# Attention-FFN kernel on eight cores: two of five fills of the value product taken in fp32 instead of three bf16 products

## The chip, the cores and the metric

One Trainium2 chip. The kernel is one program that runs on all eight NeuronCores at once, each on its own 512 tokens, with no traffic between the cores. The metric is the device time in microseconds (us) of the slowest core.

## The reference

x is 4 batches of 1024 tokens of width 256, the context 77 keys of width 256 for each batch. One layer is computed:

```python
x = x + xattn(layernorm(x), ctx)            # 16 heads of 16, softmax over 77 keys, output projection
x = x + ffn(layernorm(x))                   # 256 -> 1024 -> 256, exact gelu
# ffn's two matrices and their inputs are block-quantised: blocks of 32 share the
# exponent of their largest magnitude, mantissas are rounded to 3 bits
weights = softmax(Q K^T / 4)
attn    = weights V                          # 'bhqk,bhkd->bhqd'
```

The part that changes is the last line, the product of the softmax's exponentials with the values. It is computed unnormalised, with a column of ones in V that gives the row sums.

## The kernel before

**Tiling.** A core has 512 tokens in four tiles t of 128, and two halves u of two tiles each (t // 2). The 77 keys of the 16 heads are packed as 10 units of 128 rows per half: per group g of 8 heads one unit with the 13 last keys of all 8 heads (j = 0), and four units with the first 64 keys of two heads each (j = 1 to 4). Two units make a fill f = 0..4, so a half has five fills. For a fill TensorE writes 512 columns of scores into one PSUM bank (`scores`, four bf16 products a unit: high and low parts of Q and K, and the subtraction of the maximum), ScalarE takes the exponential into `prob` in fp32 (`exp`, L785), and VectorE computes the low part `p_lo` = prob minus its upper 16 bits, in bf16 (`p_low`, L970). `pv(t, f)` then multiplies for each unit of the fill the high part with the values' high part, the high part with the values' low part, and the low part with the values' high part (L491, L492, L493). The exponentials are the stationary operand (128 x 128), the values the moving one: 34 columns for j > 0 (two heads of 16 and two columns of ones), 136 for j = 0. The result of a tile is one PSUM bank, PV0 + t % 2. `v_main` is the fp32 tile of values from which the two parts `vm_part` were made; it stays in SBUF.

**What follows.** When `pv(t, 4)` is through, VectorE takes the reciprocal of the row sums (`reciprocal_sums`, L983) and scales (`normalise`, L988, writes `attn`). TensorE transposes `attn` (`attn_transpose`, L504), ScalarE copies it, TensorE projects it (`wo_project`, L512 and L514, fp32), VectorE adds the residual (`residual1`, L995) and takes the statistics of the second layer norm (L999, L1003, L1007). GpSimd takes the root (`root2`, L267). Then come the quantised input `xq` (by GpSimd for tiles 0 and 1, L333 and L335, by VectorE for tiles 2 and 3, L1031 and L1036), its transposes (`xq_transpose`, L543), the two FFN products and the output's residual (L1095) with four stores on SyncE's queue.

**The FFN's weights** are quantised meanwhile: VectorE takes block maxima and exponents (`weight_block_max` L939, `weight_scale` L1051, `weight_magnitudes` L943), GpSimd adds and subtracts in quarters (`round_weights`, L323 and L326), TensorE transposes them (`weight_transpose`, L527).

**What sets the order.** Each engine's program is written out by hand as a list of calls, and engines wait for one another on semaphores that count: `s_exp` counts exponentials, `s_plo` low parts, `s_pv` finished tiles, `s_attn` normalised tiles. `pv` of the first tile of a half (t = 0 and 2) waits for the low part of its fill; the second tile follows on TensorE and needs no wait of its own. On TensorE the stretch of interest runs: scores(1, 3), pv(0, 3), scores(1, 4), pv(0, 4), pv(1, 0) to pv(1, 3), scores(1, 5), pv(1, 4), scores(1, 6), scores(1, 7), attn_transpose(0), scores(1, 8), scores(1, 9), pv(2, 0), attn_transpose(1), wo_project(0), pv(2, 1) to pv(2, 3), weight_transpose(0, 0), pv(2, 4), wo_project(1), pv(3, 0), pv(3, 1), attn_transpose(2), pv(3, 2) to pv(3, 4), weight_transpose(0, 1). In scores(u, n), n is the unit; in `weight_transpose(n, f)` and the other weight calls the first number is the matrix. On VectorE, p_low(1, 0) stands behind weight_scale(1, 1), and normalise(1), p_low(1, 2) to p_low(1, 4), residual1(0) follow one another; the block of the change in `_(dve)` shows it.

Of the kernel before, what the change touches and what calls it, by code (L numbers as in the profile page):

```python
# [29 lines left out]
BF16 = mybir.dt.bfloat16  # L30
# [4 lines left out]
P = 128  # L35
# [5 lines left out]
HALF = 2 * P  # L41
NH = TOK // HALF
# [7 lines left out]
UNITS = G * (1 + GH // 2)  # L50
# [11 lines left out]
TINY = 2.0 ** -126  # L62
EXPONENT, HALF_BIT = 0x7F800000, 0x00400000
M_BITS = 3
DVE_X = [2, 3]
POOL_BLOCKS = [24, 24, 24, 16]
POW_F32 = 2.0 ** (23 - 1 - M_BITS + 1)
POW_BF16 = 2.0 ** (7 - M_BITS)
assert 0 < REST <= SLOT and GH * SLOT == P and HB * SUB == P
# [11 lines left out]
def xattn_ffn(nc, x, ctx, wk, wq, wv, wo, bias, row_bias, w_fc, w_proj, const32, const16, fold16, select, out):  # L81
    es = ExitStack()
    with es:
        def sb(name, shape, dt=F32):
            return es.enter_context(nc.sbuf_tensor(name, shape, dt))
# [28 lines left out]
        v_main = sb("v_main", [P, PAIRS, VW])  # L114
# [22 lines left out]
        prob = sb("prob", [P, NH, UNITS, HALF])  # L137

        p_hi = prob[:, :, :, :].rearrange("p u n k -> p (u n k)").bitcast(BF16).rearrange("p (u n k two) -> p u n k two", u=NH, n=UNITS, two=2)[:, :, :, :, 1]
        p_lo = sb("p_lo", [P, NH, UNITS, HALF], BF16)  # L140
        rsum = sb("rsum", [P, NT, H])
        attn = sb("attn", [P, NT, D])
        attnT = sb("attnT", [P, NT, G, P])
# [47 lines left out]
        s_sc, s_exp, s_plo, s_pv = (sem(n) for n in ("scores_done", "exp_done", "p_lo_ready", "pv_done"))  # L191
# [188 lines left out]
        def _(pe):  # L380
            mm, transpose = nc.tensor.matmul, nc.tensor.transpose
# [90 lines left out]
            def pv(t, f):  # L472

                u = t // 2
                if t % 2 == 0:
                    pe.wait_ge(s_plo, 5 * u + f + 1)
                if f == 0:
                    pe.wait_ge((s_vm, s_vr)[t] if t < 2 else s_attn, 2 if t < 2 else t - 1)
                if t == 0 and f == 0:
                    for ready in (s_vhm, s_vhr, s_vlm, s_vlr):  # L480
                        pe.wait_ge(ready, 1)
                rows = slice((t % 2) * P, (t % 2 + 1) * P)
                bank = ps[:, PV0 + t % 2, 0:PAIRS * VW].rearrange("p (j c) -> p j c", c=VW)
                for n in (2 * f, 2 * f + 1):
                    g, j = n // 5, n % 5
                    hi, lo = p_hi[:, u, n, rows], p_lo[:, u, n, rows]
                    if j == 0:
                        dst, values = bank[:, 4 * g:4 * g + 4, :], [v[:, g, :, :] for v in vr_part]
                    else:
                        dst, values = bank[:, 4 * g + j - 1, :], [v[:, 4 * g + j - 1, :] for v in vm_part]  # L490
                    mm(dst, hi, values[0], start=(n == 0), stop=False, skip_group_check=True)  # L491
                    mm(dst, hi, values[1], start=False, stop=False, skip_group_check=True)  # L492
                    i = mm(dst, lo, values[0], start=False, stop=(j > 0), skip_group_check=True)  # L493
                if f == UNITS // 2 - 1:
                    i.then_inc(s_pv, 1)
# [429 lines left out]
        def _(dve):  # L925
# [41 lines left out]
            def p_low(u, f):  # L967
                dve.wait_ge(s_exp, 5 * u + f + 1)
                units = slice(2 * f, 2 * f + 2)
                v.tensor_tensor(p_lo[:, u, units, :], prob[:, u, units, :], p_hi[:, u, units, :], ALU.subtract).then_inc(s_plo, 1)  # L970
# [173 lines left out]
            maxima(1, 7)  # L1144
            p_low(0, 2)
            weight_block_max(1, 0)
            p_low(0, 3)
            weight_scale(1, 0)
            p_low(0, 4)
            weight_magnitudes(1, 0)  # L1150
            weight_block_max(1, 1)
            reciprocal_sums(0)
# [4 lines left out]
            reciprocal_sums(1)  # L1157
            p_low(1, 1)
            normalise(1)
            for f in range(2, 5):  # L1160
                p_low(1, f)
            residual1(0)
            ln2_stats(0)
            ln2_moments(0)
# [129 lines left out]
```

## Time and profile before

| | |
|---|---|
| Time, median of 3 runs | 71.81 us (71.39 to 72.04) |
| The profiled execution, its own time | 71.07 us |
| Span of its slowest core (core 7), first to last instruction | 69.5 us |
| Spans of the eight cores | 66.6 to 69.5 us |
| Busy in the span: TensorE matmul / weight load | 54.7 / 37.0 us |
| Busy in the span: VectorE / ScalarE / GpSimd | 55.9 / 36.5 / 40.6 us |

The time is measured around the whole execution, the span from the slowest core's first instruction to its last: 1.6 us lie outside it. Busy times are sums over the whole span; which engine holds up the others changes from stage to stage. PE is TensorE's matmuls, PEld its weight loads, DVE VectorE, ACT ScalarE, POOL GpSimd. A matmul's recorded duration holds the time until its last result is out, and the next one starts before that; what a stream of matmuls costs is the distance from start to start.

### The profile page before, as it was taken

The numbers are of one execution on the slowest core, as the hardware profiler recorded it, in microseconds if no ns is written. First come the engines' busy times: TensorE is split into PE (matmuls) and PEld (weight loads), VectorE is DVE, ScalarE is ACT, GpSimd is POOL, SyncE is SP. The second block draws the span as 40 slices with busy tenths as digits, with TensorE's granted clock in tenths as the row PEclk, the third lists the DMA queues.
The fourth block names the chain that finished last, engine by engine and source line by source line (L and its number), as shares of the span: only waits on it lengthen the run. The fifth ranks groups of instructions, "written<-read, shape, count | busy, mean of one in ns | idle before, by whom it ended". The sixth has DMA issues, their size and how long they took to land.

```text
span 69.5 us, 1705 instructions; the slowest of 8 cores (66.6 to 69.5 us)
## 1 busy us (share of the span) xinstructions
PE 54.7 (79%) x479; PEld 37.0 (53%) x479; DVE 55.9 (80%) x130; ACT 36.5 (53%) x76; POOL 40.6 (58%) x58
## 2 busy tenths in 40 slices
PE   0999749688699979797949947897898939895940
PEld 0333238346467957585928736784554214783820
DVE  2801573999996999999999998797899999999130
ACT  0070216554228753356064826689895919965900
POOL 5200224979629999975889970899861445673000
PEclk9999999999999999999999999999999999999998
DMA  0497999610069000000000000000000000002222
GB/s 0 60 181 189 294 310 352 260 53 0 5 156 434 28 5 0 0 0 5 9 0 0 0 0 0 0 9 0 0 5 0 0 0 0 0 9 75 75 75 75
DMA packets 2744, 4.63 MB, mean 67 GB/s; under 512 B 658, under 2 KB 1568, under 8 KB 2608
## 3 DMA queue, kind: packets, MB, share of 16 engines
q1 hardware_dynamic: 2132, 4.31, 19.7%
q10 hardware_dynamic: 604, 0.23, 2.1%
q8 instruction: 4, 0.07, 0.4%
q14 instruction: 4, 0.03, 0.2%
HBM read 4.00 MB, written 0.52 MB: 65 GB/s over the span
## 4 chain that ended last, share of the span: by engine, by line
PE 32%; DVE 27%; issue 16%; DMA 8%; POOL 7%; ACT 5%; DVEq 1%; POOLq 0%; ACTq 0%
DMA x_in<-x 8%; DVE p_lo L970 6%; PE ps L413 6%; PE ps L441 4%; DVE neg_max L977 3%; PE ps L607 3%; POOL rstd L267 2%; DVE h_mag L939 2%; DVE xq L1036 2%; DVE hq L225 2%; PE ps L560 2%; DVE w_mag L939 2%; DVE w_mag L943 2%; PE ps L570 1%; ACT hid L806 1%
## 5 line engine op out<-in xcount | busy, mean ns | idle before, releaser
L970 DVE TENSOR_TENSOR p_lo<-prob 128x512 bf16<-128x512 f32 x10 | 10.6, 1074 | 0.0
L267 POOL TENSOR_TENSOR rstd<-mv,neg_half 128x1 f32<-128x1 f32 (+1 forms) x6 | 3.9, 650 | 10.8 <-DVE mv L960 8.2
L785 ACT ACTIVATE prob<-ps 128x512 f32<-128x512 f32 x10 | 6.0, 598 | 5.7 <-PE ps L468 5.4
L225 POOL TENSOR_TENSOR hq<-hid,h_mag 128x768 bf16<-128x768 f32 (+1 forms) x4 | 5.5, 1372 | 5.1 <-DVE h_mag L943 5.1
L387 PE MATMUL ps<-idle 128*128 128x512 bf16 x16 | 6.4, 588 | 1.9 <-DVE idle L1108 1.9
L977 DVE TENSOR_REDUCE neg_max<-ps 128x4 bf16<-128x308 f32 x16 | 6.7, 464 | 0.5 <-PE ps L441 0.5
L441 PE MATMUL ps<-kb_hi,q_hi 128*128 128x256 bf16 (+1 forms) x32 | 4.3, 232 | 1.9 <-DVE neg_max L977 1.0
L323 POOL TENSOR_TENSOR wf_nat<-wf_nat,w_mag 128x512 f32<-128x512 f32 x4 | 4.6, 1157 | 1.9 <-DVE w_mag L943 1.9
L326 POOL TENSOR_TENSOR wp_q<-wp_nat,w_mag 128x512 bf16<-128x512 f32 x4 | 5.3, 1320 | 0.6
L491 PE MATMUL ps<-vm_part,prob 128*128 128x34 bf16 x32 | 4.0, 178 | 1.9 <-DVE p_lo L970 1.9
L465 PE MATMUL ps<-q_hi,kb_hi 128*128 128x256 bf16 x20 | 5.4, 271 | 0.0
L828 ACT ACTIVATE hqT<-ps 128x512 bf16<-128x512 bf16 x8 | 4.7, 601 | 1.4 <-PE ps L595 1.4
L468 PE MATMUL ps<-maxT,sel 128*128 128x256 bf16 x20 | 5.4, 272 | 0.0
L467 PE MATMUL ps<-q_hi,kb_lo 128*128 128x256 bf16 x20 | 5.4, 272 | 0.0
L466 PE MATMUL ps<-q_lo,kb_hi 128*128 128x256 bf16 x20 | 5.4, 272 | 0.0
L323 POOL TENSOR_TENSOR wp_nat<-wp_nat,w_mag 128x512 f32<-128x512 f32 x4 | 4.6, 1158 | 1.0 <-DVE w_mag L943 1.0
L939 DVE TENSOR_REDUCE h_mag<-hid 128x16 f32<-128x512 f32 x8 | 5.2, 675 | 0.0
L326 POOL TENSOR_TENSOR wf_q<-wf_nat,w_mag 128x512 bf16<-128x512 f32 x4 | 4.7, 1163 | 0.9 <-POOL wf_nat L323 0.5
L387 PEld LDWEIGHTS ps<-idle 128*128 128x128 bf16 x16 | 2.1, 138 | 5.7 <-issue 5.7
L806 ACT ACTIVATE hid<-ps 128x512 f32<-128x512 f32 x8 | 4.7, 602 | 0.9 <-PE ps L560 0.9
L560 PE MATMUL ps<-wfT,xqT 128*128 128x512 bf16 x16 | 4.8, 378 | 0.0
L607 PE MATMUL ps<-wpT,hqT 128*128 128x256 bf16 x32 | 4.6, 272 | 0.0
(134 smaller groups left out, 163.7 us busy)
## 6 DMA issues: line engine op xcount, KB each, us to landing
wf_nat<-w_fc SPq DMA_DIRECT2D x2, 512.0 KB, 9.8
wp_nat<-w_proj SPq DMA_DIRECT2D x1, 1024.0 KB, 4.9
x_in<-x SPq DMA_DIRECT2D x2, 256.0 KB, 6.3
out<-y SPq DMA_DIRECT2D x4, 128.0 KB, 1.8
wkT<-wk SPq DMA_DIRECT2D x1, 256.0 KB, 6.1
wqT<-wq SPq DMA_DIRECT2D x1, 256.0 KB, 8.7
wvT<-wv SPq DMA_DIRECT2D x1, 256.0 KB, 9.0
woT<-wo SPq DMA_DIRECT2D x1, 256.0 KB, 9.9
```

What stands on the lines that cost most here:

```text
L225: return engine.tensor_tensor(hq[:, t, cols].rearrange("p (b k) -> p b k", k=BLK), hid[:, t, cols].rearrange("p (b k) -> p b k", k=BLK), h ...
L323: g.tensor_tensor(w, w, m, ALU.add).then_inc(s_wadd, 1)
L326: g.tensor_tensor(dst, w, m, ALU.subtract).then_inc(s_wq, 1)
L387: mm(ps[:, PV0, :], idle[:, 0:P], idle[:, :], start=True, stop=True)
L441: last = mm(dst[:, :, keys], q_hi[:, c // 2, tok(2 * u + i)], k[:, 4 * (c % 2):4 * (c % 2) + 4, :], start=True, stop=True)
L465: mm(dst, kb_hi[:, g, cols], q_hi[:, g, half(u)], start=True, stop=False)
L560: i = mm(dst, xqT[:, t, k, :], wfT[:, k, cols], start=False, stop=(k == KC - 1))
L607: i = mm(dst, hqT[:, t, m, :], wpT[:, m, :], start=False, stop=(m == MC - 1))
L785: a(prob[:, u, 2 * f:2 * f + 2, :].rearrange("p a n -> p (a n)"), ps[:, SC0 + (5 * u + f) % 2, :], ACT.Exp, scale=DH ** -0.5).then_inc(s_e ...
L939: return v.tensor_reduce(dst, src.rearrange("p (b k) -> p b k", k=BLK), AX.X, ALU.max, apply_absolute_value=True)
L970: v.tensor_tensor(p_lo[:, u, units, :], prob[:, u, units, :], p_hi[:, u, units, :], ALU.subtract).then_inc(s_plo, 1)
L977: v.tensor_reduce(neg_max[:, 2 * u + i, 4 * c:4 * c + 4], ps[:, max_bank(u, s), 0:4 * KEYS].rearrange("p (h k) -> p h k", h=4), AX.X, ALU. ...
```

## The change

A constant SPLIT = 3 is added. Fills 0 to 2 of each half are as before. In fills 3 and 4 (units 6 to 9, all with j > 0) `pv` issues one product per unit: the whole fp32 exponentials as the stationary operand, the fp32 values `v_main` as the moving one, accumulated in the same bank. The low parts of these fills are not computed: four calls of p_low go, six stay, and the tile p_lo shrinks from ten units a half to six. For fills 3 and 4 the first tile of a half waits for the exponential of the fill in place of its low part.

```diff
@@ -62,6 +62,7 @@
 M_BITS = 3
+SPLIT = 3
 DVE_X = [2, 3]
@@ -137,7 +138,7 @@
-        p_lo = sb("p_lo", [P, NH, UNITS, HALF], BF16)
+        p_lo = sb("p_lo", [P, NH, 2 * SPLIT, HALF], BF16)
@@ -472,8 +473,10 @@
                 u = t // 2
-                if t % 2 == 0:
-                    pe.wait_ge(s_plo, 5 * u + f + 1)
+                if t % 2 == 0 and f < SPLIT:
+                    pe.wait_ge(s_plo, SPLIT * u + f + 1)
+                elif t % 2 == 0:
+                    pe.wait_ge(s_exp, 5 * u + f + 1)
@@ -483,6 +486,10 @@
                 for n in (2 * f, 2 * f + 1):
                     g, j = n // 5, n % 5
+                    if f >= SPLIT:
+                        dst, values = bank[:, 4 * g + j - 1, :], v_main[:, 4 * g + j - 1, :]
+                        i = mm(dst, prob[:, u, n, rows], values, start=False, stop=True, skip_group_check=True)
+                        continue
                     hi, lo = p_hi[:, u, n, rows], p_lo[:, u, n, rows]
@@ -1144,9 +1151,7 @@
             p_low(0, 2)
             weight_block_max(1, 0)
-            p_low(0, 3)
             weight_scale(1, 0)
-            p_low(0, 4)
             weight_magnitudes(1, 0)
@@ -1157,8 +1162,7 @@
             p_low(1, 1)
             normalise(1)
-            for f in range(2, 5):
-                p_low(1, f)
+            p_low(1, 2)
             residual1(0)
```

On TensorE, around pv(2, 3), weight_transpose(0, 0) and pv(2, 4), the order before was (MATMUL rows; wf_q are the transposes of the quantised weights, p_lo_ready counts low parts):

```order
L491 MATMUL ps<-vm_part,prob 128x34 [waits p_lo_ready]
L492 MATMUL ps<-vm_part,prob 128x34
L493 MATMUL ps<-vm_part,p_lo 128x34
...
L527 MATMUL ps<-c,wf_q 128x128 [waits weights_quantised]
L527 MATMUL ps<-c,wf_q 128x128 x7
L491 MATMUL ps<-vm_part,prob 128x34 [waits p_lo_ready]
```

and at the same place in the changed kernel (its lines stand 7 further on from there):

```order
L491 MATMUL ps<-v_main,prob 128x34 [waits exp_done]
L491 MATMUL ps<-v_main,prob 128x34
L534 MATMUL ps<-c,wf_q 128x128 [waits weights_quantised]
L534 MATMUL ps<-c,wf_q 128x128 x7
L491 MATMUL ps<-v_main,prob 128x34 [waits exp_done]
```

Six products of a fill have become two, and the wait is for ScalarE's exponential. On VectorE, from reciprocal_sums(1) on, before (rsum is the reciprocal, attn the normalised tile, x the residual):

```order
L983 RECIPROCAL rsum<-ps 128x16 [waits pv_done]
L970 TENSOR_TENSOR p_lo<-prob 128x512 [waits exp_done]
L988 TENSOR_TENSOR attn<-ps,rsum 128x256 [waits dve_step]
L970 TENSOR_TENSOR p_lo<-prob 128x512 [waits exp_done] x3
L995 TENSOR_TENSOR x<-ps,x_in 128x256 [waits wo_done]
```

and now:

```order
L990 RECIPROCAL rsum<-ps 128x16 [waits pv_done]
L977 TENSOR_TENSOR p_lo<-prob 128x512 [waits exp_done]
L995 TENSOR_TENSOR attn<-ps,rsum 128x256 [waits dve_step]
L977 TENSOR_TENSOR p_lo<-prob 128x512 [waits exp_done]
L1002 TENSOR_TENSOR x<-ps,x_in 128x256 [waits wo_done]
```

Two of the three low parts ahead of the residual of tile 0 are gone. The orders of ScalarE, GpSimd and SyncE are the same.

## Rows read from the trace of the kernel before

**Rows 1.** The page: busy times of the engines over the span, and the granted clock.
```profile
PE 54.7 (79%) x479; PEld 37.0 (53%) x479; DVE 55.9 (80%) x130; ACT 36.5 (53%) x76; POOL 40.6 (58%) x58
...
PEclk9999999999999999999999999999999999999998
```
**Rows 2.** The chain that ended last, 40 to 49 us: start us, us, what.
```profile
40.48 1.53 DVE p_lo L970
42.01 0.34 DVE x L995
...
43.57 0.57 POOL rstd L267
...
48.76 0.27 PE ps L543 x2
```
**Rows 3.** PE's timeline, 31.8 to 45 us: start us, us, instruction [idle before <-releaser].
```profile
31.80 0.18 PE L491 MATMUL ps<-vm_part,prob 128*128 128x34 bf16 x1
...
32.99 0.18 PE L491 MATMUL ps<-vm_part,prob 128*128 128x34 bf16 x1 [0.44 <-DVE p_lo L970]
...
35.30 0.27 PE L468 MATMUL ps<-maxT,sel 128*128 128x256 bf16 x1
36.49 0.41 PE L504 MATMUL ps<-c,attn 128*128 128x128 f32 x2 [0.92 <-DVE attn L988]
...
37.84 0.18 PE L493 MATMUL ps<-vm_part,p_lo 128*128 128x34 bf16 x1
38.12 0.41 PE L504 MATMUL ps<-c,attn 128*128 128x128 f32 x2
...
39.35 0.18 PE L491 MATMUL ps<-vm_part,prob 128*128 128x34 bf16 x1
39.38 0.18 PE L492 MATMUL ps<-vm_part,prob 128*128 128x34 bf16 x1
...
40.70 0.18 PE L491 MATMUL ps<-vm_part,prob 128*128 128x34 bf16 x1 [0.79 <-DVE p_lo L970]
...
42.16 0.18 PE L491 MATMUL ps<-vm_part,prob 128*128 128x34 bf16 x1 [0.70 <-DVE p_lo L970]
...
44.12 0.41 PE L504 MATMUL ps<-c,attn 128*128 128x128 f32 x2 [0.28 <-DVE attn L988]
...
44.93 0.61 PE L527 MATMUL ps<-c,wf_q 128*128 128x128 bf16 x8
```
**Rows 4.** Timeline of PEld and PE, 10.1 to 13.3 us: the fp32 products (columns as above).
```profile
10.19 0.97 PEld L394 LDWEIGHTS ps<-ctxT,wkT 128*128 128x128 f32 x8
10.22 1.09 PE L394 MATMUL ps<-ctxT,wkT 128*128 128x77 f32 x8
11.33 1.97 PE L413 MATMUL ps<-xnT,wqT 128*128 128x256 f32 x8
```
**Rows 5.** Timelines of DVE, ACT and POOL, 30 to 46 us (columns as above).
```profile
30.63 0.68 DVE L970 TENSOR_TENSOR p_lo<-prob 128x512 bf16<-128x512 f32 x1
...
35.82 0.41 DVE L988 TENSOR_TENSOR attn<-ps,rsum 128x256 f32<-128x256 f32 x1
...
37.90 4.11 DVE L970 TENSOR_TENSOR p_lo<-prob 128x512 bf16<-128x512 f32 x3
...
45.19 0.26 DVE L983 RECIPROCAL rsum<-ps 128x16 f32<-128x16 f32 x1 [0.17 <-PE ps L493]
...
37.87 0.60 ACT L785 ACTIVATE prob<-ps 128x512 f32<-128x512 f32 x1 [0.49 <-PE ps L468]
...
38.52 1.49 POOL L323 TENSOR_TENSOR wp_nat<-wp_nat,w_mag 128x512 f32<-128x512 f32 x1
40.15 1.31 POOL L326 TENSOR_TENSOR wp_q<-wp_nat,w_mag 128x512 bf16<-128x512 f32 x1
43.57 0.56 POOL L267 TENSOR_TENSOR rstd<-mv,neg_half 128x1 f32<-128x1 f32 x1 [2.10 <-DVE mv L1007]
```
**Rows 6.** Busy us by stretch: PE, PEld, DVE, ACT, POOL, clock, DMA share, GB/s.
```profile
39.30:42.30 3.00, 1.51 (x33) 1.17 (x32) 3.00 (x3) 1.76 (x2) 2.02 (x2) 1.00 0.00 0
...
49.70:57.00 7.30, 5.86 (x32) 2.64 (x32) 6.95 (x19) 5.24 (x11) 3.57 (x5) 1.00 0.00 1
57.00:64.00 7.00, 5.88 (x56) 4.16 (x55) 6.76 (x19) 5.50 (x15) 4.01 (x3) 1.00 0.07 21
```

## The prediction

> **What bounds the kernel now.** I read the page first: DVE (55.9 us) and PE (54.7 us) are both busy four fifths of the span, so sums over the span don't say which of them a change must relieve [rows 1]. Next came the chain that ended last. Between 40 and 49 us it runs through the last low part p_low(1, 4), which ends at 42.01, the residual of tile 0, the root on POOL at 43.57, and reaches the first transposes of xq on PE at 48.76 [rows 2]. Then I read the stage of the change engine by engine. I call the stretch from the first product of pv(0, 3) at 31.80 to the first transpose of weight_transpose(0, 1) at 44.93 the attention stretch: 13.13 us on PE [rows 3]. In it PE waits five times for DVE, three times for a low part and twice for a normalised tile. The rows show 0.44, 0.92, 0.79, 0.70 and 0.28 us, 3.13 us together, counted from the modelled end of the matmul before. From start to start each gap is some 0.16 us longer: the matmul at 35.30 would be followed 0.11 us later by the next one of a stream, at 35.41, and that comes at 36.49, which is 1.08 us for the 0.92 of the row. So 3.13 + 5 x 0.16 = 3.93 us. Between 37.84 and 38.12 there is a further gap of 0.28 - 0.03 = 0.25 us ahead of attn_transpose(1), behind which normalise(1) is late too. Together PE stands still for 4.2 us of the 13.1, and its work in the stretch is 8.9 us. DVE is the engine without a pause there: 3.00 of 3.00 us in the stretch from 39.30, with three instructions in it [rows 6]. Behind the attention stretch DVE stays nearly full, 6.95 of 7.30 us and 6.76 of 7.00 us [rows 6], in a fixed order; a start that comes earlier there is carried on.
>
> **What goes on DVE.** Four low parts. Those of half 0 cost some 0.6 us each (recorded 0.68 at 30.63, of which the next instruction overlaps a little). Those of half 1 cost far more: three take 4.11 us [rows 5], and the last one alone 1.53 from 40.48 to 42.01 [rows 2], though each handles the same 128 x 512. POOL's L323 and L326 run beside them, and they are drawn out as well: 1.49 at 38.52 [rows 5]. DVE and POOL take turns here. I take two of the three as 4.11 x 2/3 = 2.7 to 2 x 1.53 = 3.1 us. In all DVE loses 1.2 + 2.9 = 4.1 us of work, of which 2.9 lie right ahead of residual1(0).
>
> The Trainium skill, "SBUF — State Buffer", section "SBUF: two separate sides", has a rule for this: a VectorE operation with two SBUF inputs and a GpSimd operation that reads SBUF share a port pair as an exclusive lock, and the second to start is blocked until the first ends. The rows agree as far as they go (0.6 us alone, 1.53 beside L323). By the rule, removing a low part also gives POOL back what it waited, and the low part left, p_low(1, 2), stays long. A sum that took each low part as 0.6 us would put the relief ahead of residual1(0) at 1.2 us in place of 2.9.
>
> **What comes on PE.** 4 tiles x 2 fills x 2 units = 16 fp32 products in place of 48 bf16 ones. A bf16 product of 34 columns costs 25 to 29 ns from start to start (39.35, 39.38), so three are 78 ns. The trace has no fp32 product of 34 columns. The nearest is the projection of the keys with 77 columns [rows 4]: four products leave eight weight loads and eight matmuls, so one product is two passes. The eight loads take 0.97 us to the end of the last, which lasts 0.19; (0.97 - 0.19) / 7 = 111 ns a pass. The matmuls give (1.09 - 0.28) / 7 = 116 ns with the first gap, which is longer. With 256 columns it is (1.97 - 0.38) / 7 = 227 ns. 77 and 256 columns are not in proportion to 116 and 227, so at 77 columns it is the load of 128 x 128 fp32 that sets the pace, not the columns, and 34 columns can't be cheaper by their number while that load stays. I take 112 ns a pass, 224 ns a product. The bounds: below, 78 ns, no dearer than the three products replaced, if the load hid wholly; above, 2 x 227 = 454 ns, the row of 256 columns. The value is that of 77 columns, the nearer row in every respect (one small moving operand behind a full load, accumulated in one bank).
>
> So each product adds 224 - 78 = 146 ns, a fill of a tile 0.29 us, all sixteen 2.34 us (bounds 0 and 6.0 us).
>
> The Trainium skill, "TensorE: Matmul & The Clock Gate", section "LDWEIGHTS (loading the stationary operand)", puts a weight load at its columns over 1.2, 107 ns for 128, and its section "Weight-path perf modes" keeps the fast load from fp32 operands. That rule speaks against this change: the dear part of a product with 34 columns is its stationary operand, and the change makes just that the slow one. By 107 ns a pass the sum would be 16 x (214 - 78) = 2.2 us instead of 2.34.
>
> **The sum.** With the low parts gone, does any of PE's six gaps stay? Going through in PE's order: pv(0, 3) starts at 31.80 as before (the exponential of fill 3 is long there) and ends 0.29 later; scores(1, 4) follows; pv(0, 4) no longer waits, starts 0.3 earlier and ends where it did, so reciprocal_sums(0) comes no later. pv(1, 3) and pv(1, 4) add 0.29 each, and attn_transpose(0) is reached at 35.41 + 0.58 = 35.99. It needs normalise(0), which stood at 35.82 to 36.23 [rows 5]; DVE has lost 1.2 us of work ahead of it, and even after waiting for pv(0, 4) it should be done at about 35.4. PE doesn't wait, and is 0.5 us ahead there. attn_transpose(1) is then reached at about 37.4, and normalise(1) should end at about 37.2. wo_project(0) ends near 38.6; pv(2, 2) needs p_low(1, 2), which I get at about 38.5: 0.1 to 0.3 us of slack. pv(2, 3) and pv(2, 4) need exponentials: fill 3 of half 1 is long there, and the last, at 37.87 + 0.60 before [rows 5], comes half a microsecond earlier, some 2 us ahead of its use at 40.0. attn_transpose(2) and pv(3, f) find their tile. So in the sum all gaps close and PE becomes the bound: 8.93 + 2.34 = 11.27 us for the stretch instead of 13.13, which is 1.86 us less. DVE alone could come 3 us earlier to residual1(0) (about 38.9 for 42.01), but then stops for PE ahead of reciprocal_sums(2) and (3). The latter, at 45.19 before with 0.17 us of idle time [rows 5], is the point at which the gain is handed on: 1.8 us earlier. POOL stood idle for 2.10 us ahead of its root at 43.57 [rows 5], so its last weights and round_x(0) follow: L323 and L326 end by about 40.6 for 41.46, the root starts at about 41.1, and the transposes of xq come near 46.9 for 48.76. From there the order and the durations are those of before, on all engines, the same 1.9 us earlier. ScalarE has no more to do: its table load and copies move with PE. The DMAs of the inputs are long through; the stores at the end go with their tiles. The shrunk tile p_lo costs and saves no time.
>
> Profiled execution: 71.07 - 1.86 = 69.2 us, 2.6% less. Its 71.07 us lies below the median of the runs, 71.81; the same 2.6% of the median gives 69.9 us, which I take.
>
> **The rivals.**
> - Cheap product. If the fp32 load hides wholly, the 16 products cost no more than the 48, and PE could gain all 4.2 us. DVE then bounds: it gains 2.9 us ahead of residual1(0) and is nearly full behind it. The time is 71.07 - 2.9 = 68.2, of the median 68.9. For it: nothing in the rows. Against it: 111 ns a pass at 77 columns. Near it stands a rule of the Trainium skill, "FP8 and Floating Point Precision", section "TensorE Precision Notes": true fp32 is four passes through the array, and four passes at the 25 ns of a bf16 product would be 100 ns; the trace shows two records a product, at 111.
> - Gaps that stay. DVE still has the low parts of fills 0 to 2, and its slack ahead of normalise(0), normalise(1) and p_low(1, 2) is a few tenths, in a stretch where POOL draws single instructions out by 0.9 us. If the gaps ahead of attn_transpose(0) and (1) stay at 1.08 + 0.25 us, the gain is 4.17 - 1.33 - 2.34 = 0.5: 70.6, of the median 71.3, within what can't be told from no change.
> - Loss behind the stretch. The FFN's DVE instructions meet POOL's in another phase; one or two more that are drawn out by 0.4 to 0.9 us take the gain to about 1.0: 70.1, of the median 70.8.
> - Slower: TensorE's clock. The granted clock is 1.00 throughout, the low share comes only when PE's work is over [rows 1, 6]. The changed stretch holds sixteen products in which the array gets 34 columns in 112 ns. If the clock fell to its lower level, 1.2 GHz, between 38 and 45 us, the columns there would take twice the time. PE's stream without loads that are slow anyway is some 4.5 us of that, so +4.5 - 1.9 = +2.6: 73.7. It decides from a fall of 2 us of such stream on. Against it: at 10.2 to 11.3 us the same kind of product ran at the full clock, and before the change PE worked only 1.51 of 3.00 us from 39.30 on at clock 1.00; now it is fuller there [rows 4, 6]. A product at the upper bound (454 ns) ends on the same side: 6.0 - 4.2 = 1.8 us slower, by the rows of 77 columns excluded.
> - That the change does not do what it says: the order shows the products and waits in their place, so this has no chance of its own.
>
> **How the numbers follow.** The forecast 0.60 (its own range 69.2 to 70.5); loss behind the stretch 0.12; cheap product 0.07; gaps that stay 0.15; slower 0.06. A measurement of this kernel tells about 1% (0.7 us) from no change. Faster by over 1% are the forecast, the loss behind and the cheap product, 0.79; within 1% the gaps that stay, 0.15; slower 0.06. The range reaches from the cheap product to the gaps that stay, 68.8 to 71.5 us, and leaves out the slower case and the edges.
>
> **What would show it.** Right: L491 on v_main has 32 records (two a product) with starts 112 ns apart; the low parts are six; from pv(0, 3) to weight_transpose(0, 1) PE needs about 11.3 us with no wait over 0.2; DVE waits for PE ahead of the reciprocals of tiles 2 and 3, which it didn't; the transposes of xq come 1.9 us earlier; residual1(0) 3 us. Wrong: starts 25 or 220 ns apart; a wait of PE for attn or p_lo of over 0.5 us; a clock below 1.00 ahead of the last stretch; POOL or DVE rows behind 45 us that are drawn out where they weren't.

## The result, and the profile after

The changed kernel takes 68.89 us (median of 4 runs, 68.74 to 70.25) for 71.93 us before (median of 4, 71.39 to 73.37): ratio 0.964, 95% interval 0.959 to 0.969. 69.9 us were predicted. Some executions of any of these kernels fall into a slower state, in which cores of one die show a lower granted clock; every ratio here leaves them out and compares with the kernel before run on the same occasion, so it need not be the quotient of two medians. The profiled execution took 68.74 us for 71.07, 3.3% less; the forecast had 2.6%.

The page of the changed kernel, slowest core (core 3); the last row is the chain that ended last, by engine:

```profile
span 67.2 us, 1665 instructions; the slowest of 8 cores (64.5 to 67.2 us)
...
PE 55.2 (82%) x463; PEld 39.8 (59%) x463; DVE 51.2 (76%) x126; ACT 36.0 (54%) x76; POOL 38.8 (58%) x58
...
PEclk9999999559999999999999999999999999999999
...
PE 58%; DVE 13%; issue 9%; DMA 9%; ACT 4%; POOL 1%; DVEq 0%; ACTq 0%; POOLq 0%
```

PE's busy time is 0.5 us more and DVE's is 4.7 us less [rows 1]; the chain now runs mostly through PE (58% of the span, 32% before). The clock row shows one fall, in the eighth and ninth slice, 12 to 15 us, long ahead of the change; more on it at the end.

PE's timeline of the changed kernel, core 3 (start us, us, instruction; L491 is now the fp32 product, L511 the transposes of attn, L534 those of the weights, L550 those of xq):

```profile
31.62 0.53 PE L491 MATMUL ps<-v_main,prob 128*128 128x34 f32 x4
31.99 0.28 PE L466 MATMUL ps<-q_hi,kb_hi 128*128 128x256 bf16 x1
...
32.43 0.53 PE L491 MATMUL ps<-v_main,prob 128*128 128x34 f32 x4
...
35.55 0.38 PE L511 MATMUL ps<-c,attn 128*128 128x128 f32 x2
...
36.53 0.27 PE L469 MATMUL ps<-maxT,sel 128*128 128x256 bf16 x1
37.12 0.41 PE L511 MATMUL ps<-c,attn 128*128 128x128 f32 x2
...
38.74 0.58 PE L491 MATMUL ps<-v_main,prob 128*128 128x34 f32 x4
39.16 0.61 PE L534 MATMUL ps<-c,wf_q 128*128 128x128 bf16 x8
39.61 0.58 PE L491 MATMUL ps<-v_main,prob 128*128 128x34 f32 x4
...
42.78 0.61 PE L534 MATMUL ps<-c,wf_q 128*128 128x128 bf16 x8
...
46.27 0.27 PE L550 MATMUL ps<-c,xq 128*128 128x128 bf16 x2
```

No row here has a wait in brackets, where the kernel before had five [rows 3]. The attention stretch runs from 31.62 to 42.78, 11.16 us for 13.13; from there to the transposes of xq it is 3.49 us for 3.83 [rows 2, 3].

All records of the line of the fp32 products:

```profile
L491 PEld LDWEIGHTS ps<-v_main,prob x32: 188/192/192, 31.5 to 42.6; 128*128 128x128 f32 x32
L491 PE MATMUL ps<-v_main,prob x32: 197/277/278, 31.6 to 42.7; 128*128 128x34 f32 x32
```

Two passes a product, and the load lasts 192 ns as at the keys' projection. A run of eight passes, pv(3, 3) and pv(3, 4), starts at 41.92 and the next matmul at 42.78: 108 ns a pass. A run of four behind a long bf16 matmul is cheaper: the next matmul comes 0.37 us after its start (31.62 to 31.99), not 4 x 0.112 = 0.45. There the second pass starts 31 ns behind the first and the others 112 ns apart; behind a short matmul the first gap is 81 ns.

DVE and POOL of the changed kernel, core 3:

```profile
33.28 1.53 DVE L977 TENSOR_TENSOR p_lo<-prob 128x512 bf16<-128x512 f32 x1
...
34.82 0.41 DVE L995 TENSOR_TENSOR attn<-ps,rsum 128x256 f32<-128x256 f32 x1
...
36.56 0.41 DVE L995 TENSOR_TENSOR attn<-ps,rsum 128x256 f32<-128x256 f32 x1
36.89 1.20 DVE L977 TENSOR_TENSOR p_lo<-prob 128x512 bf16<-128x512 f32 x1
38.61 0.42 DVE L1002 TENSOR_TENSOR x<-ps,x_in 128x256 f32<-128x256 f32 x1 [0.52 <-PE ps L521]
...
40.30 0.26 DVE L990 RECIPROCAL rsum<-ps 128x16 f32<-128x16 f32 x1 [0.45 <-PE ps L491]
...
43.05 0.26 DVE L990 RECIPROCAL rsum<-ps 128x16 f32<-128x16 f32 x1 [0.54 <-PE ps L491]
...
33.21 1.05 POOL L327 TENSOR_TENSOR wp_q<-wp_nat,w_mag 128x512 bf16<-128x512 f32 x1
...
40.72 0.56 POOL L268 TENSOR_TENSOR rstd<-mv,neg_half 128x1 f32<-128x1 f32 x1 [0.54 <-DVE mv L1014]
```

DVE, which had no pause here [rows 6], now waits for PE three times. The low part at 33.28 is p_low(1, 0): it starts 0.07 us behind L327 of POOL and ends half a microsecond after that one's end at 34.26. POOL's wait ahead of its root is 0.54 us for 2.10 [rows 5]. In the kernel before, core 7, the same low part started together with L326 and was first:

```profile
34.27 0.69 DVE L970 TENSOR_TENSOR p_lo<-prob 128x512 bf16<-128x512 f32 x1
34.88 1.03 DVE L943 TENSOR_SCALAR w_mag<-w_mag 128x32 int32<-128x32 int32 x1
...
34.27 1.60 POOL L326 TENSOR_TENSOR wp_q<-wp_nat,w_mag 128x512 bf16<-128x512 f32 x1
```

There L326 was drawn out, and so was VectorE's next instruction, L943, of 32 elements a partition. From the start of the low part to that of normalise(0) it is 1.55 us before (34.27 to 35.82) and 1.54 now (33.28 to 34.82): who is first changed, and VectorE lost nothing by it here.

**One clock for all runs.** The eight cores of a profile differ by up to 4 us in when their first projection of Q starts (8.6 to 12.8 us in e7_fill4_only) and by up to 2 us from there to the scores, so times are hard to compare below 1%. From the start of the last matmul of scores(0, 9) on, the cores agree within a few hundredths in most stages; the medians hide the exceptions, which are cores 1 and 7 of e1_all_low_parts, cores 2 and 3 of e6_half0_only (aT(0) at 7.2) and a choice in the FFN that falls differently from core to core (below). The table gives, for each kernel, how many us after that matmul the named instruction starts, the median of its eight cores in one profiled execution (differences of the timeline's starts). aT is the first matmul of attn_transpose, wT(0, 1) the first transpose of the stretch's end, xqT the first transpose of xq, y(0) the first residual2.

| kernel | aT(0) | aT(1) | residual1(0) | wT(0, 1) | xqT(0) | y(0) | end |
|---|---|---|---|---|---|---|---|
| before | 7.01 | 8.65 | 12.46 | 15.45 | 19.29 | 32.53 | 40.12 |
| changed | 6.25 | 7.82 | 9.31 | 13.48 | 16.97 | 30.35 | 37.93 |
| e1_all_low_parts | 7.11 | 8.65 | 12.46 | 16.01 | 19.50 | 32.79 | 40.40 |
| e2_no_low_part | 6.12 | 7.75 | 9.24 | 12.15 | 16.08 | 28.94 | 36.57 |
| e3_products_twice | 8.04 | 9.39 | 10.89 | 16.85 | 20.33 | 33.25 | 40.89 |
| e4_eight_columns | 6.23 | 7.82 | 9.31 | 13.47 | 16.94 | 30.33 | 37.89 |
| e5_half1_only | 7.01 | 8.65 | 10.14 | 14.31 | 17.80 | 30.81 | 38.39 |
| e6_half0_only | 6.27 | 7.82 | 11.63 | 14.62 | 18.45 | 31.42 | 38.98 |
| e7_fill4_only | 6.67 | 8.30 | 10.65 | 14.38 | 17.87 | 30.89 | 38.44 |
| e8_fills_2_to_4 | 6.48 | 7.82 | 9.32 | 13.88 | 17.37 | 30.21 | 37.78 |
| e9_between | 6.13 | 7.77 | 9.86 | 13.46 | 17.16 | 30.09 | 37.66 |
| e10_between_scores | 5.90 | 8.03 | 9.49 | 13.22 | 16.78 | 29.63 | 37.19 |
| e11_exponent_first | 6.28 | 7.82 | 9.31 | 13.48 | 16.97 | 30.11 | 37.69 |
| e12_between_scores_again | 5.89 | 8.02 | 9.49 | 13.21 | 16.78 | 29.63 | 37.19 |

Before against changed: 2.19 us. Of them 1.97 arise in the attention stretch and 0.35 from there to the transposes of xq; the FFN up to y(0) takes 13.38 for 13.24 us, which gives 0.14 back. Of the 2.33 us between the two profiled executions, the slowest cores (3 now, 7 before) show 2.15 behind that matmul; the rest lies ahead of it, between the first projection of Q and the scores (17.91 us now, 18.15 before), where nothing was changed. The ratio's 3.6% of 71.93 us is 2.6 us; the 0.4 us over the trace's 2.19 is within what single executions scatter.

### The profile page after: what moved, and what is told of

The parts are those of the page before. It is cut to its first block, busy times and chain, and to the rows that moved or that the text cites. A ratio compares the mean times of both kernels' runs of the same rounds, so it can differ in the third digit from the quotient of the medians.

```text
span 67.2 us, 1665 instructions; the slowest of 8 cores (64.5 to 67.2 us)
## 1 busy us (share of the span) xinstructions
PE 55.2 (82%) x463; PEld 39.8 (59%) x463; DVE 51.2 (76%) x126; ACT 36.0 (54%) x76; POOL 38.8 (58%) x58
## 4 chain that ended last, share of the span: by engine, by line
PE 58%; DVE 13%; issue 9%; DMA 9%; ACT 4%; POOL 1%; DVEq 0%; ACTq 0%; POOLq 0%
DMA x_in<-x 9%; PE ps L414 8%; PE ps L521 5%; PE ps L491 5%; PE ps L442 4%; PE ps L534 3%; PE ps L466 3%; PE ps L614 3%; DVE h_mag L946 2%; PE ps L468 2%; PE ps L469 2%; PE ps L467 2%; DVE xq L1043 2%; DVE hq L226 2%; PE ps L567 2%
## 5 line engine op out<-in xcount | busy, mean ns | idle before, releaser
L977 DVE TENSOR_TENSOR p_lo<-prob 128x512 bf16<-128x512 f32 x6 | 7.2, 1193 | 0.0
L388 PE MATMUL ps<-idle 128*128 128x512 bf16 x16 | 5.0, 478 | 1.9 <-DVE idle L1115 1.9
L414 PE MATMUL ps<-xnT,wqT 128*128 128x256 f32 x16 | 5.8, 516 | 0.0
L327 POOL TENSOR_TENSOR wf_q<-wf_nat,w_mag 128x512 bf16<-128x512 f32 x4 | 4.5, 1114 | 0.9 <-POOL wf_nat L324 0.5
L327 POOL TENSOR_TENSOR wp_q<-wp_nat,w_mag 128x512 bf16<-128x512 f32 x4 | 4.5, 1114 | 0.6
L780 ACT ACTIVATE q_hi<-ps,b_in 128x256 bf16<-128x256 f32 x4 | 1.9, 476 | 5.1 <-PE ps L414 5.1
## 6 DMA issues: line engine op xcount, KB each, us to landing
woT<-wo SPq DMA_DIRECT2D x1, 256.0 KB, 10.1
```

Source lines behind the costliest of these rows:

```text
L327: g.tensor_tensor(dst, w, m, ALU.subtract).then_inc(s_wq, 1)
L414: i = mm(ps[:, Q0 + n, 0:HALF], wqT[:, k, n * P:(n + 1) * P], xnT[:, k, half(u)], start=(k == 0), stop=(k == KC - 1))
```

## The experiments

**The products without the relief.**

> The changed kernel with all ten low parts computed again at their old places on VectorE; the four of fills 3 and 4 are read by nobody (the low-part tile has its old size). My theory: the gain comes from VectorE's work that goes, and TensorE's fp32 passes are a cost that it pays for. Then VectorE reaches residual1(0) as late as in the kernel before, the fp32 products of pv(3, 3) and pv(3, 4) add 0.55 us in front of the reciprocal of tile 3, and the time is 0 to 0.7 us over the kernel before (ratio 1.00 to 1.01). Rival: the gain comes from TensorE's wait being for the exponential and no longer for the low part, the work on VectorE being immaterial: then it is as fast as the changed kernel, ratio 0.96 to 0.97.

```diff
+            p_low(0, 3)        # behind weight_block_max(1, 0)
+            p_low(0, 4)        # behind weight_scale(1, 0)
...
-            p_low(1, 2)
+            for f in range(2, 5):
+                p_low(1, f)
```

Measured: 73.86 us, ratio 1.022 (1.012 to 1.033), above the expected 1.00 to 1.01; in the table the end comes 0.28 us later than before, within what was expected. DVE on core 5, and PE's wait there:

```profile
35.38 4.11 DVE L978 TENSOR_TENSOR p_lo<-prob 128x512 bf16<-128x512 f32 x3
39.41 0.41 DVE L1003 TENSOR_TENSOR x<-ps,x_in 128x256 f32<-128x256 f32 x1
...
41.60 0.41 PE L512 MATMUL ps<-c,attn 128*128 128x128 f32 x2 [1.54 <-DVE attn L996]
```

Three low parts in 4.11 us as before [rows 5], residual1(0) at 12.46 as before, and PE, no longer waiting for a low part, waits longer for the normalised tile. The rival, that the wait for the exponential makes the gain, has fallen: the gain is DVE's work that went.

The time over the expected one goes with the clock of single cores, which the median of the table hides. Core 1, the slowest in all four runs with a mean granted clock of 0.929 to 0.953, has its second fall of the profiled execution at 47.4 us, 0.7 us behind the start of wT(0, 1); core 7 has one at 43.6 us, 0.6 us ahead of it. Core 1 and then core 7 (columns as in [rows 6]):

```profile
47.50:50.80 3.30, 3.30 (x16) 2.71 (x16) 2.12 (x10) 2.07 (x4) 2.34 (x5) 0.50 0.02 5
...
43.60:46.90 3.30, 3.30 (x17) 2.88 (x17) 1.23 (x6) 1.43 (x2) 2.50 (x5) 0.50 0.02 5
```

In the table's measure core 1 ends at 41.66 and core 7 at 42.12, where the median is 40.40: 3.4 us at 1.2 GHz cost them 1.3 and 1.7 us, nearly all of it ahead of the transposes of xq. Ahead of the falls PE had been busy for 2.45 of 4.00 us (core 1, from 43.0) and 1.85 of 3.40 us (core 7, from 40.0), at a granted clock of 1.00. Where the falls of the other runs lay is not on record. So it is the table's 0.28, and not this kernel's time, that tells what the fp32 products cost here.

**The relief without the price.**

> The changed kernel with fills 3 and 4 multiplied by two bf16 products (high part with both parts of the values) in place of the one fp32 product; the product of the low part is left out of the computation. This gives VectorE's relief without the slow weight loads. My theory: TensorE is the bound from pv(0, 3) to the transposes of xq, so this is faster than the changed kernel by most of 16 x (0.20 - 0.05) = 2.4 us, until VectorE bounds: I expect 1.0 to 1.8 us less than the changed kernel, ratio to the kernel before 0.94 to 0.95. Rival: VectorE bounds in the changed kernel already, and the fp32 loads are hidden: no more than 0.3 us less than the changed kernel, ratio 0.96.

```diff
-                        i = mm(dst, prob[:, u, n, rows], values, start=False, ...)
+                        for k in range(2):
+                            i = mm(dst, p_hi[:, u, n, rows], vm_part[k][:, 4 * g + j - 1, :], ...)
```

Measured: 67.73 us, ratio 0.936 (0.928 to 0.944) for the 0.94 to 0.95 expected; the end is 1.36 us ahead of the changed kernel's, wT(0, 1) 1.33 us. PE of this run, core 0:

```profile
35.92 0.41 PE L512 MATMUL ps<-c,attn 128*128 128x128 f32 x2 [0.79 <-DVE attn L996]
...
45.89 0.27 PE L551 MATMUL ps<-c,xq 128*128 128x128 bf16 x2 [0.30 <-POOL xq L336]
```

As expected: with cheap products PE waits for DVE at aT(0) and for POOL at the transposes of xq. So in the changed kernel PE is the bound, and the fp32 products cost 1.3 us net of what DVE would let through, against a kernel that also leaves the low part's product out.

**Twice the products, and fewer columns.**

> The changed kernel with each of the 16 fp32 products issued twice (its part of the sum is counted double). If TensorE is the bound of the stretch and a further product costs its two loads, 16 x 0.224 = 3.6 us more than the changed kernel, of which the stretch to weight_transpose(0, 1) shows it all: about 72.3 us, ratio to the kernel before 1.01. Rival (loads hidden or TensorE not the bound): under 1 us more, ratio below 0.98.

> The changed kernel with the fp32 products cut to 8 of their 34 columns (26 columns a product are left out of the computation). If the weight load sets the pace, starts within a product stay 111 to 112 ns apart and the time is the changed kernel's within 0.3 us. If columns set it (34 x 4 passes), starts come closer and TensorE's stretch loses over 0.5 us.

```diff
+                        for k in range(2):      # e3: the product issued twice
...
-                        dst, values = bank[:, 4 * g + j - 1, :], v_main[:, 4 * g + j - 1, :]
+                        dst, values = bank[:, 4 * g + j - 1, 0:8], v_main[:, 4 * g + j - 1, 0:8]   # e4
```

The lines of the products in e3 (core 7) and in e4 (core 5), each fence one kernel:

```profile
L492 PEld LDWEIGHTS ps<-v_main,prob x64: 188/192/192, 33.0 to 47.5; 128*128 128x128 f32 x64
L492 PE MATMUL ps<-v_main,prob x64: 197/278/278, 33.1 to 47.5; 128*128 128x34 f32 x64
```

```profile
L491 PEld LDWEIGHTS ps<-v_main,prob x32: 188/192/192, 31.4 to 42.5; 128*128 128x128 f32 x32
L491 PE MATMUL ps<-v_main,prob x32: 175/256/256, 31.5 to 42.6; 128*128 128x8 f32 x32
```

e3: 73.08 us, ratio 0.996 (0.988 to 1.003) for the 1.01 expected. In the table wT(0, 1) is 3.37 us later, or 211 ns for each further product (3.6 us and 224 ns were expected), and the end 2.96 us; PE is the bound, and the FFN stage took 0.46 us less there, which is a matter of its own (below). e4: a single run, 68.64 us, and the table's row is the changed kernel's within 0.04 us at every point. A quarter of the columns changes the recorded duration from 277 to 256 ns and not the pace, so the columns do not set it. That the load of the 128 x 128 fp32 operand does is what is left: in the changed kernel the loads of a run start 108 to 112 ns apart throughout, also where the first two passes start 31 ns apart. No run changed the size of the load.

**Where on the way the gain arises.**

> The fp32 products in half 1 alone; half 0 has its ten bf16 products' parts and the low parts p_low(0, 3) and p_low(0, 4) back at their old places. My theory: in half 0 the change gains about 0.75 us by the first transpose of attn (VectorE comes to normalise(0) earlier) and its price on TensorE lies in waits. So this kernel should have attn_transpose(0) where the kernel before has it (7.0 us behind the start of scores(0, 9), for 6.25 in the changed kernel) and the rest of the changed kernel: 0.5 to 0.8 us slower than the changed kernel. Rival: only the low parts of half 1 matter (1.5 us each beside POOL), and half 0's fp32 products are pure cost: as fast as the changed kernel or up to 0.9 us faster.

> The fp32 products in half 0 alone; half 1 with bf16 products and all its low parts. My theory: residual1(0) again stands behind three low parts that take turns with POOL, so most of the gain is gone; 0.5 to 0.9 us less than the kernel before, 1.3 to 1.7 us more than the changed kernel. Rival (only half 1 matters): as slow as the kernel before, within 0.2 us in the trace.

> Only the last fill of each half in fp32 (8 products), p_low(0, 3) and p_low(1, 3) back. TensorE has 0.8 to 1.0 us less work than in the changed kernel, VectorE 0.6 + 1.5 us more. If TensorE is the only bound of the changed kernel's stretch, this is faster by up to 0.9 us. My theory: pv(2, 3), which TensorE reaches 0.3 us behind the end of p_low(1, 2), would wait for p_low(1, 3), 1.5 us longer beside POOL: 0.4 to 0.9 us slower than the changed kernel.

```diff
-                    if f >= SPLIT:
+                    if (u, f) in FULL:
# e5: FULL = [(1, 3), (1, 4)]   e6: [(0, 3), (0, 4)]   e7: [(0, 4), (1, 4)]
# the low parts of the other fills are back in their old places
```

e5: 69.84 us, ratio 0.982 (0.976 to 0.989). aT(0) stands at 7.01, the old place to the hundredth, and the end is 0.46 us behind the changed kernel's, just under the 0.5 to 0.8 expected. e6: 71.33 us, ratio 1.002 (0.998 to 1.007), which alone would speak for the rival. The table doesn't: aT(0) at 6.27 and aT(1) at 7.82 are the changed kernel's, residual1(0) is 0.83 us earlier than before and wT(0, 1) and xqT(0) as much. The end is 1.14 us earlier than before, more than the 0.5 to 0.9 expected, 0.3 of it in the FFN. It is 1.05 us behind the changed kernel's, less than the 1.3 to 1.7 expected. So the half's gain is in the trace, while the time of the slowest core does not show it. That ratio compares unlike clocks: the slowest core has a mean granted clock of 0.951 in six of the ten runs of e6, and of 0.974 to 1.00 in the runs of the kernel before that it is compared with. DVE of e6 on core 4:

```profile
36.68 4.11 DVE L978 TENSOR_TENSOR p_lo<-prob 128x512 bf16<-128x512 f32 x3
40.71 0.41 DVE L1003 TENSOR_TENSOR x<-ps,x_in 128x256 f32<-128x256 f32 x1
```

e7: 70.36 us, ratio 0.979 (0.971 to 0.988), the end 0.51 us behind the changed kernel's, as expected. Its PE on core 2 shows why half the price didn't pay:

```profile
41.99 0.18 PE L499 MATMUL ps<-vm_part,prob 128*128 128x34 bf16 x1 [0.79 <-DVE p_lo L978]
```

The wait of 0.79 us for p_low(1, 3) is the old one [rows 3]. Both halves and both fills take part in the gain: the first half brings attn_transpose(0) forward by 0.75 us, the second half residual1(0) by 2.3 us more (12.46 to 10.14 with it alone).

> Three fills of each half in fp32 (2 to 4), of whose units one has 136 columns of the remaining keys' values. TensorE gets 4 tiles x (1 product of 34 columns, 0.1 to 0.15 us over the three it replaces, and 1 of 136 columns, 2 passes of about 0.115 for 3 x 0.059: 0.05 us) = 0.6 to 0.8 us more work; two further low parts go. If TensorE is the bound of the changed kernel: 0.3 to 0.8 us slower than it. If VectorE's low parts still bind there (p_low(1, 2) ahead of pv(2, 2)): up to 0.5 us faster.

```diff
# FULL also has (0, 2) and (1, 2); p_low(0, 2) and p_low(1, 2) go
+    dst, values = ... if j else (bank[:, 4 * g:4 * g + 4, :], v_rest[:, g, :, :])
```

70.47 us, ratio 0.976 (0.962 to 0.991). wT(0, 1) and xqT(0) come 0.40 us later than in the changed kernel, as a PE that bounds would have it; residual1(0) stays, so p_low(1, 2) bound nothing there. The FFN stage is 0.54 us shorter, and by the end this kernel is 0.15 us ahead in the table, which was not expected. The expectation's sign held in the stretch, not at the end.

**Another order for the same products.**

> The changed kernel's instructions on TensorE in another order, nothing else: the 16 fp32 products stand singly between long matmuls (those of scores and of wo_project), so that the first of a product's two weight loads runs beside a matmul of 109 or 216 ns. In the changed kernel that holds for three fills, where the first pass costs 31 ns in place of 112. Theory: TensorE is the bound and each product moved saves 0.03 to 0.08 us, 0.5 to 0.9 us in all, of which VectorE's order lets through 0.3 to 0.8: ratio to the kernel before 0.95 to 0.96. Rival: a load is not hidden by the matmul ahead of it, or VectorE bounds: within 0.2 us of the changed kernel.

```diff
-            for n in range(4):
-                scores(1, n)
-            pv(0, 3)
+            scores(1, 0)
+            scores(1, 1, (0, 6), (0, 7))       # products of tile 0, units 6 and 7,
+            scores(1, 2, (0, 8), (0, 9))       # each behind one matmul of scores
...
-            wo_project(0)
+            wo_project(0, (2, 6), (2, 7))
```

70.40 us (68.84 to 71.06, too scattered for a ratio); the end is 0.27 us ahead of the changed kernel's, wT(0, 1) only 0.02, for the 0.3 to 0.8 expected. PE on core 3 (L460 is the product, L482 and L485 are scores, L544 is wo_project):

```profile
32.28 0.27 PE L482 MATMUL ps<-q_hi,kb_hi 128*128 128x256 bf16 x1
32.39 0.31 PE L460 MATMUL ps<-v_main,prob 128*128 128x34 f32 x2
32.53 0.28 PE L485 MATMUL ps<-q_lo,kb_hi 128*128 128x256 bf16 x1
...
39.69 0.68 PE L544 MATMUL ps<-woT,attnT 128*128 128x256 f32 x2
40.20 0.31 PE L460 MATMUL ps<-v_main,prob 128*128 128x34 f32 x2
40.34 0.68 PE L544 MATMUL ps<-woT,attnT 128*128 128x256 f32 x2
```

Between matmuls of scores a product costs 32.53 - 32.39 = 0.14 us, as expected: its first load runs beside the 109 ns ahead of it. Between those of wo_project nothing is won: L544's two passes need 40.20 - 39.69 = 0.51 us, where two in a row need 0.43, since their own slow load now stands behind the product's. The theory held for bf16 neighbours and failed for fp32 ones.

> The changed kernel's instructions in another order on TensorE and VectorE. The run e9_between showed that a product between two bf16 matmuls of 256 columns costs 31 + 112 ns, but that one between the fp32 matmuls of wo_project makes the next of these 299 ns for 216, so that nothing is won there, and that attn_transpose(0) waited for VectorE. Here ten products stand between matmuls of scores, none in wo_project, and VectorE does the reciprocal and the scaling of tile 0 ahead of the block maxima of the second weight matrix. If TensorE is the bound, the first transpose of wf_q for half 1 comes 0.3 to 0.6 us earlier than in the changed kernel (13.48 us behind the start of scores(0, 9)), and the whole 0.3 to 1.0 us. If the later block maxima make GpSimd the bound (its rounding of wp starts later), the transposes of xq come no earlier than 16.97.

```diff
+            attn_transpose(0)
+            pv(2, 0)
+            scores(1, 8, (2, 6), (2, 7))
...
+            reciprocal_sums(0)
+            p_low(1, 0)
+            normalise(0)
             weight_block_max(1, 1)
-            reciprocal_sums(0)
             weight_scale(1, 1)
-            p_low(1, 0)
             weight_magnitudes(1, 1)
-            normalise(0)
```

> The kernel of e10_between_scores once more, with more rounds, since its first interval was wide: by its trace it needs 37.19 us from scores(0, 9) to the end for 37.93 of the changed kernel and 40.12 of the kernel before, so about 2.9 us less than the kernel before: ratio 0.955 to 0.965. If e11_exponent_first is right it should be 0.2 to 0.4 us faster than that one.

e10: 69.32 us, ratio 0.963 (0.949 to 0.978); e12, the same kernel: 68.74 us, ratio 0.965 (0.961 to 0.969). Both tables are alike to 0.01 us: wT(0, 1) 0.26 us ahead of the changed kernel, just under what was expected, the end 0.74. What stays of PE's waits is one for an exponential, in e12 on core 7:

```profile
37.09 0.38 PE L460 MATMUL ps<-v_main,prob 128*128 128x34 f32 x2 [0.26 <-ACT prob L816]
```

By the trace this is the best of the kernels that compute everything. By the time alone it cannot be told from the changed kernel: its 0.961 to 0.969 overlaps 0.959 to 0.969, taken on another occasion. Of e11_exponent_first, which ran beside it, it is 0.50 us ahead in the table (0.2 to 0.4 expected); the ratios, 0.965 and 0.975 (0.967 to 0.983), just overlap.

**The FFN's half microsecond.**

> The changed kernel with ln2_magnitudes(2) (L950, the exponents of tile 2's block maxima) called ahead of ln2_moments(3) on VectorE. In the changed kernel six of eight cores need 13.38 us from the first transpose of xq to the first residual2, two need 12.92. On core 3 L950 starts at 47.86 together with GpSimd's L336 and takes 0.64 us; on core 5 it starts at 45.65, as L336 does there too, and takes 0.17. Theory: the 0.46 us are decided by who gets there first, and with L950 some 0.15 us earlier VectorE is first on all cores: 12.9 us on all eight, the whole 0.3 to 0.5 us less than the changed kernel. Rival: the difference has another cause (arrival of gelu's output): 13.38 on most cores as before.

```diff
             ln2_scale(2)
+            ln2_magnitudes(2)
             ln2_moments(3)
-            ln2_magnitudes(2)
```

The changed kernel, core 3 and then core 5:

```profile
47.86 0.61 POOL L336 TENSOR_TENSOR xq<-xn,x_mag 128x256 bf16<-128x256 f32 x1
47.86 0.64 DVE L950 TENSOR_SCALAR x_mag<-x_mag 128x8 int32<-128x8 int32 x1
...
45.65 0.65 POOL L336 TENSOR_TENSOR xq<-xn,x_mag 128x256 bf16<-128x256 f32 x1
45.65 0.17 DVE L950 TENSOR_SCALAR x_mag<-x_mag 128x8 int32<-128x8 int32 x1
```

Both start in the same hundredth of a microsecond, and one of them has to wait: on core 3 DVE's 8 elements a partition take 0.64 us, on core 5 they take 0.17 and POOL 0.04 more. From xqT(0) to y(0) core 3 needs 13.39 us and core 5 12.92. e11, core 3 and core 5:

```profile
48.59 0.65 POOL L336 TENSOR_TENSOR xq<-xn,x_mag 128x256 bf16<-128x256 f32 x1
48.60 0.17 DVE L950 TENSOR_SCALAR x_mag<-x_mag 128x8 int32<-128x8 int32 x1
...
45.63 0.61 POOL L336 TENSOR_TENSOR xq<-xn,x_mag 128x256 bf16<-128x256 f32 x1
45.63 0.63 DVE L950 TENSOR_SCALAR x_mag<-x_mag 128x8 int32<-128x8 int32 x1
```

69.96 us, ratio 0.975 (0.967 to 0.983). The expectation failed: called earlier, L950 still starts together with L336. The outcome still varies from core to core: six cores need 13.14 us, two (1 and 5) 13.57. The link between who is first and the 0.43 to 0.46 us holds on all sixteen cores of the two kernels: where L950 takes 0.63 or 0.64 us the stage is the longer one (six cores of the changed kernel, two of e11), where it takes 0.17 the shorter one. That the instruction's place in VectorE's order decides who is first is not shown: VectorE is first on six cores in e11 for two in the changed kernel, but e3_products_twice, whose order there is the changed kernel's, has five. What holds L950 back until L336 starts is not settled; POOL's L334, whose end in the changed kernel is 0.15 us ahead of both starts on either core, is the nearest candidate and was not tried. The shorter stage of e11, 13.14 us for 12.92, is not explained either.

## Why the prediction was right, and where its sizes were off

- **What bounds.** Right. DVE's low parts held up PE, and the low parts of half 1, taking turns with POOL, were the dear ones: e1 has no gain with all four in place, and those of half 1 alone hold residual1(0) at 11.63 (e6), where it comes at 10.14 without them (e5). The turn-taking was seen anew at p_low(1, 0), 0.69 us before and 1.53 after the change, when it came to start just behind L327; no run took POOL's work away. This agrees with the lock that the Trainium skill describes in "SBUF — State Buffer", section "SBUF: two separate sides", by which the VectorE operation is blocked until GpSimd's ends; 34.26 + 0.55 is its end at 34.81.
- **PE becomes the bound.** Right, by e2 and e3. The stations on the way, counted from the first product of pv(0, 3): attn_transpose(0) at 4.19 predicted, its row at 35.55 is 3.93; residual1(0) at 7.1, measured 6.99; reciprocal_sums(3) at 11.59, measured 11.43.
- **The price of a product, 224 ns and 2.34 us in all.** The mechanism was right, the term too large. A pass of 112 ns holds inside a run of fp32 passes. The prediction charged it for the first pass of every fill as well, where the load runs beside the bf16 matmul ahead: three fills come to 0.37 us each, three behind short matmuls to 0.42, the eight passes of tile 3 to 0.86: 3.2 us. Less the 48 products at 26 ns, 1.25 us, this is 1.96 us added in place of 2.34. Doubling them cost 211 ns a product (e3), and with 8 columns nothing changed (e4), so the upper bound of 454 ns, taken from 256 columns, is out, and so is the lower one of 78.
- **All gaps close, 8.93 + 2.34 = 11.27 us.** Measured 11.16. With the right price it would have been 10.89: some 0.27 us of gaps stayed that the sum had closed, so two errors of opposite sign met, and that 11.27 came out so near is in part luck. Most of it stands ahead of attn_transpose(1): the last matmul of scores(1, 9) starts at 36.53, so 0.11 us of it and 0.25 us of pv(2, 0) end at 36.89, and the transposes start at 37.12, 0.23 us later. That gap was 0.25 us before and has stayed, since the low part ahead of normalise(1) is still there. The two errors hang together: the prediction had PE reach this point 5.6 us behind the first product and normalise(1) end at 5.4. It ended at 5.35 (36.56 + 0.41), as forecast, but PE with its cheaper products was there at 5.27 and had to wait.
- **The same durations from there on.** This step was off by 0.35 us and by 0.14. From wT(0, 1) to xqT(0) PE had waited for POOL and ScalarE in the kernel before (0.28 us ahead of the transposes of xq); POOL came earlier by more than PE, as the prediction's own numbers for it said, but the sum took the 1.86 us on unchanged. In the FFN the phase of DVE against POOL moved, as the rival of the loss behind the stretch had it, at 0.14 us and not at 0.9.
- **Own time and ratio.** 1.86 us forecast, 2.19 in the trace, 2.33 between the profiled executions, some 2.6 by the ratio. The median of 68.89 us lies below the forecast's own range of 69.2 to 70.5 and is, by itself, the 68.9 of the cheap product; the ratio makes 69.2 of the 71.81 us that the forecast started from. The time alone would not tell the two apart: the passes of 112 ns and e2 do.
- **The signs.** Those of being right came: 32 records, the waits of DVE for PE, residual1(0) 3.15 us earlier; the transposes of xq came 2.32 us earlier for the 1.9. Of those of being wrong two came in part: a clock below 1.00 ahead of the last stretch, on core 3 at 12 to 15 us, and a row behind 45 us that is drawn out, L950.

The slower rival, a fall of the clock, didn't come about in the profiled execution: behind the stretch's start the granted clock is 1.00 on all cores of the changed kernel but for the ends. It is no idle one: in e1, which has the same fp32 products, two cores fell there and lost 1.3 and 1.7 us. The cheap product would have given 2.9 us; with products that are indeed cheap, e2 has 3.55 us from before (40.12 - 36.57), more than that rival's sum had: 3.21 up to the transposes of xq and 0.38 in the FFN, where the sum had 2.9 and nothing. Why the first came to 3.21 is not shown.

## What to carry to other kernels

Where one engine's product is made cheaper for another engine to feed, ask which of the two becomes the bound and size the new term by the slowest part of the instruction: here a pass with a 128 x 128 fp32 stationary operand, 112 ns at 8, 34 and 77 columns. That cost is partly hidden behind a long bf16 matmul, so single fp32 products between such matmuls cost 0.14 us and a run of them 0.22 each; between fp32 matmuls nothing was won. An operation that takes turns with another engine can be worth far more, when removed, than it costs by itself: two low parts of half 1, 0.6 us each by themselves, brought residual1(0) forward by 2.3 us (e5).

## What the runs showed beyond that

- L950 and L336 start in the same hundredth of a microsecond, and 0.43 to 0.46 us of the FFN hang on who is first (0.18 in e8), differently on cores of one execution. Over the kernels of the table the stage from xqT(0) to y(0) takes 12.84 to 13.39 us on single cores with the same instructions (13.14 to 13.57 in e11, where two of them are exchanged), and this decides small gains at the end as much as the edit does (e8, e9).
- In most of the profiles some cores have a short stretch at the 1.2 GHz level between 9.6 and 17.0 us, ahead of everything that was changed. The page of the changed kernel has one (two slices of 1.7 us in its clock row), and this core stands at 0.975 of the clock in the list of cores:

```profile
core 3: 67.2 us, clock 0.975
```

- Falls behind that point are rarer: e1 has the two shown above, and in e6 the four cores of one die have 15 us at 0.81 (cores 2 and 3 from about 21, cores 0 and 1 from about 46 us). The slowest core of a profile was often one with a low clock, and this is what blurred the ratios of e1 and e6.
